# A shifted-window transformer block on one core: the three-column shift moves from the DMAs into GpSimd's copies

## The chip, the core and the metric

The kernel runs on one core of one Trainium2 chip. The metric is the device time of one execution in microseconds. The core's engines are TensorE (PE, with its weight loads as PEld), VectorE (DVE), ScalarE (ACT), GpSimd (POOL) and SyncE (SP, which here only issues DMAs); sixteen DMA engines move data between HBM and the on-chip buffer.

## The reference, cut to what matters

```python
B, C, H, W = x.shape                      # 16, 192, 56, 56, float32
x = jnp.transpose(x, (0, 2, 3, 1))
shortcut = x
xn = _ln(x, norm1_g, norm1_b)
xs = jnp.roll(xn, (-SHIFT, -SHIFT), axis=(1, 2))            # SHIFT = 3
xw = xs.reshape(B, H // WS, WS, W // WS, WS, C)             # WS = 7
xw = xw.transpose(0, 1, 3, 2, 4, 5).reshape(-1, N, C)       # N = 49 tokens
...                                       # qkv, scores + bias + mask, softmax, attention, projection
out = out.reshape(B, H // WS, W // WS, WS, WS, C).transpose(0, 1, 3, 2, 4, 5).reshape(B, H, W, C)
out = jnp.roll(out, (SHIFT, SHIFT), axis=(1, 2))
x = shortcut + out
h = _ln(x, norm2_g, norm2_b)
h = jax.nn.gelu(h @ fc1_w.T + fc1_b, approximate=False)     # 192 -> 768
x = x + (h @ fc2_w.T + fc2_b)                               # 768 -> 192
return jnp.transpose(x, (0, 3, 1, 2))
```

## The kernel before, in words

The image is cut into bands of seven rows (shifted down by three), each band into eight windows of 7x7 tokens. One *step* handles the same band of two images: 392 tokens of each. There are 64 steps (`PAIRS`): 56 plain ones, and 8 in which the band wraps round the lower edge and comes in two pieces. A step's input lies in three tiles, channels 0 to 127 of either image (`xa`) and channels 128 to 191 of both, one above the other (`xb`), each 7 rows of 56 columns.

SP (`moves`, `load`, `store`, lines 305 to 349) issues all transfers of x and of the output. The shift by three columns is made there: for every tile one DMA moves columns 3 to 55 to the front of the tile's rows (runs of 53 floats, 212 bytes), and another moves columns 0 to 2 to their end (runs of 12 bytes). That is 8 DMAs for a plain load or store and 16 for one at the edge. SP's loop is `load(s + 2)` once the window copies of step s are made, then `store(s - 2)` once its output tiles are written.

GpSimd (`to_windows`, line 1312) copies each tile from row order into token order, window by window (`xw_a`, `xw_b`); all three copies raise `xw_ready`, and TensorE's first transposes of the step (`to_tokens`, lines 393 to 405, called "xt") wait for the third. At the end `finish` (line 1331) adds the last bias and writes the token-ordered sum into `out_a`, `out_b` in row order. Between these, TensorE, VectorE and ScalarE do layer norm, the projections in split half precision (`five`, line 355, and the `weights_still` family), scores (L473), softmax, attention (L527) and the two layers of the MLP.

The work is software-pipelined by hand: iteration t of each engine's loop handles parts of steps t, t-1, t-2 and t-3 in one fixed order per engine. The order in PSUM's eight banks is the table `ORDER` (lines 200 to 211); `wait_bank` derives from it what TensorE must wait for. Nothing is scheduled at run time: each engine works through its list, so a late instruction delays all that stands behind it. In GpSimd's list the window copies stand behind `normalise(m, 5)` and `hidden_lo(r, 5)`, with `hidden_lo(r, 7)` ahead of the third; the three `finish` instructions stand ahead of `normalise(u, 0)` and `subtract_max(u, 2)`. VectorE's list of the first iterations also holds one-time work, among it `softmax_biases` (line 962), six additions of mask and position bias.

Of the kernel before, what the change touches and what calls it, by code (L numbers as in the profile page):

```python
# [29 lines left out]
B, C, H, W = 16, 192, 56, 56  # L30
WS, SHIFT, HEADS, HID = 7, 3, 6, 768
# [4 lines left out]
NW = W // WS  # L36
# [11 lines left out]
EARLY_LOADS, LATE_LOADS = 16 * 23, 16 * 11  # L48
PAIR_MOVES, EDGE_MOVES = 16 * 8, 16 * 16
WIDE = 512  # L50
CUT = W - SHIFT


def swin_block(nc, x, w_qk, w_v, w_proj, w_fc1, w_fc2, b_qk, b_v, b_proj, b_fc1, b_fc2,
# [4 lines left out]
    with ctx:  # L59
# [30 lines left out]
        score_bias = sb("score_bias", [128, 2, PH, T])  # L90


# [211 lines left out]
        def _(sp):  # L304
            def moves(tensor, a, b_, s):


                i, b = s // (B // 2), s % (B // 2) * 2
                bands = ((WS * i + SHIFT, WS, 0),) if i < ROWS - 1 else (
                    (WS * i + SHIFT, WS - SHIFT, 0), (0, SHIFT, WS - SHIFT))  # L310
                for par in range(2):
                    for row, rows, at in bands:
                        r = slice(at, at + rows)
                        for c0, c1, tile in ((0, CA, a[par]), (CA, C, b_[side(par)])):
                            image = tensor[b + par, c0:c1, row * W:(row + rows) * W].rearrange(
                                "c (r w) -> c r w", w=W)
                            yield image[:, :, SHIFT:W], tile[:, r, 0:CUT]
                            yield image[:, :, 0:SHIFT], tile[:, r, CUT:W]

# [600 lines left out]
        def _(dve):  # L920
# [131 lines left out]
            def queries_keys_lo(t, i):  # L1052
                if t == 0 and i == 3:
                    softmax_biases()
                hi, lo = ((q_hi, q_lo), (k_hi, k_lo))[i % 2]
                dve.wait_ge(qk_hi, 4 * t + i + 1)
                dve.scalar_tensor_tensor(lo[i // 2][:, :], bank("qk", i)[:, 0:T],
                                         bias[:, BQ + i % 2:BQ + i % 2 + 1], hi[i // 2][:, :],
                                         ALU.add, ALU.subtract).then_inc(qk_lo, 1)
# [17 lines left out]

            def biased(t, n):
                dve.wait_ge(s_full, 2 * PH * t + n // 2 * 2 + 2)
                wait(dve, p_exp, 2 * PH * t + n + 1 - PH)  # L1080
                dve.scalar_tensor_tensor(logits[:, n % PH, :], bank("s", n)[:, 0:T],  # L1081
                                         HD ** -0.5 / (QKV_SCALE * QKV_SCALE),
                                         score_bias[:, int(t >= PLAIN), TURN[n][1], :], ALU.mult,
                                         ALU.add).then_inc(s_biased, 1)
# [188 lines left out]
        def _(pool):  # L1273
# [28 lines left out]
            def contraction_weights():  # L1302
# [7 lines left out]
                                   ).then_inc(fc2_ready, 1)  # L1310

            def to_windows(t, i, slot):

# [4 lines left out]
                alone(pool, passed_pool)  # L1318
                pool.tensor_copy(xw[:, :].rearrange("p (w r c) -> p w r c", w=NW, c=WS),
                                 xs[:, :, :].rearrange("p r (w c) -> p w r c", c=WS)  # L1320
                                 ).then_inc(xw_ready, 1)

# [8 lines left out]
            def finish(m, i, slot):  # L1331
# [4 lines left out]
                wait(pool, out_stored[slot], moved(m - 2))  # L1336
                pool.tensor_tensor(dst[:, :, :].rearrange("p r (w c) -> p w r c", c=WS),
                                   x1[:, :].rearrange("p (w r c) -> p w r c", w=NW, c=WS),
                                   b_fc2_sb[:, part:part + 1].unsqueeze(2).unsqueeze(3)
                                   .to_broadcast([128, NW, WS, WS]), ALU.add).then_inc(out_ready, 1)  # L1340

# [145 lines left out]
```

## Time and profile before

| what | value |
|---|---|
| median of 3 runs | 3201.57 us (3196.55 to 3202.66) |
| the profiled execution's own time | 3226.94 us |
| its span, first to last instruction | 3225.1 us |
| mean granted TensorE clock | 0.983 of full speed |
| busy: PE, PEld | 2961.1 us (92%), 2056.0 us (64%) |
| busy: DVE, ACT, POOL | 2716.9 us (84%), 2207.5 us (68%), 1880.4 us (58%) |
| DMA queue q1 (SP's): packets, bytes, share of 16 engines | 708016, 78.95 MB, 30.0% |

Busy time counts what an engine executes; register, branch, semaphore and DMA-issuing instructions don't count. TensorE's two clock levels are 2.4 GHz (1.00 in the windows view) and 1.2 GHz (0.50). "issue" as the cause of an idle time means that the engine waited for nothing that the profile shows. The timeline merges neighbouring instructions of one kind, and "[3.07 <-issue]" at a row's end is the idle time before it with its cause.

### The profile page before, as it was taken

Reading aid. Unit: us, or ns where it says so; the run is one execution under the profiler, and the core shown is the slowest. Engines: PE = TensorE matmul, PEld = TensorE weight load, DVE = VectorE, ACT = ScalarE, POOL = GpSimd, SP = SyncE. Lnnn points to the kernel's source line nnn. Section 1 sums busy time; section 2 is a strip of 40 time slices with the busy share of each in tenths; the row PEclk is TensorE's granted clock in tenths of the full one; section 3 lists DMA queues with packets and bytes.
Section 4 is the critical chain, followed back from the end, with each engine's and each line's share of the span. In section 5 each row is a group of like instructions: output and inputs, shape, how many; then the busy total and the mean of one; then the engine's idle time right before and its main releaser. Section 6 shows DMA issues by size and latency. Waiting matters only on the chain.

```text
span 3225.1 us, 139592 instructions
## 1 busy us (share of the span) xinstructions
PE 2961.1 (92%) x56368; PEld 2056.0 (64%) x56368; DVE 2716.9 (84%) x7078; ACT 2207.5 (68%) x4478; POOL 1880.4 (58%) x2764
## 2 busy tenths in 40 slices
PE   4899999999999999999999999999999999999997
PEld 3666666666666666666666666666666666666664
DVE  5788888888888888888888888888888888888885
ACT  2676676676676776776766766766766767667763
POOL 3465665565565565565655655655655656566554
PEclk8899999999999999999999999999999999999998
DMA  3043342342331442342432333423324423322101
GB/s 62 10 33 25 25 33 24 27 32 20 31 33 18 33 33 18 33 29 22 33 27 24 33 24 26 33 22 29 33 20 30 30 21 33 27 24 33 25 11 24
DMA packets 711397, 88.55 MB, mean 27 GB/s; under 512 B 709488, under 2 KB 710320, under 8 KB 710768
## 3 DMA queue, kind: packets, MB, share of 16 engines
q1 hardware_dynamic: 708016, 78.95, 30.0%
q8 instruction: 461, 7.55, 1.0%
q14 instruction: 168, 1.38, 0.2%
q10 hardware_dynamic: 2752, 0.67, 0.1%
HBM read 41.01 MB, written 38.54 MB: 25 GB/s over the span
## 4 chain that ended last, share of the span: by engine, by line
PE 42%; DVE 33%; issue 12%; ACT 7%; POOL 4%; another core or an unknown queue 1%; ACTq 1%; DVEq 0%; DMA 0%; POOLq 0%
PE ps L355 22%; PE ps L572 6%; DVE h_lo L1117 5%; DVE h_hi L1112 4%; DVE stats L986 4%; DVE row_max L1088 3%; PE ps L404 3%; PE ps L473 3%; DVE logits L1081 2%; PE ps L527 2%; PE ps L504 2%; DVE v_lo L1073 2%; POOL rstd L1288 2%; ACT x L797 2%; PE ps L419 2%
## 5 line engine op out<-in xcount | busy, mean ns | idle before, releaser
L1351 POOL TENSOR_TENSOR logits<-logits,row_max 128x392 f32<-128x392 f32 x384 | 354.3, 936 | 319.7 <-DVE row_max L1088 300.8
L808 ACT ACTIVATE gelu<-ps,bias 128x392 f32<-128x392 f32 x768 | 430.2, 590 | 116.4 <-PE ps L355 112.3
L1359 POOL TENSOR_TENSOR probs<-expd,row_inv 128x392 f32<-128x392 f32 x384 | 332.4, 866 | 302.3 <-DVE row_inv L1098 289.7
L730 ACT ACTIVATE xn_tok<-ps,shift,rstd 98x192 f32<-98x192 f32 x512 | 234.1, 511 | 340.0 <-POOL shift L1291 338.4
L1345 POOL TENSOR_TENSOR h_lo<-gelu,h_hi 128x392 f16<-128x392 f32 x384 | 385.3, 1009 | 51.0 <-DVE h_hi L1112 48.3
L1284 POOL TENSOR_TENSOR var<-mv,eps_sb 98x4 f32<-98x4 f32 x256 | 51.7, 202 | 607.1 <-DVE mv L994 603.0
L1112 DVE CAST h_hi<-gelu 128x392 f16<-128x392 f32 x768 | 340.0, 456 | 3.8 <-ACT gelu L808 3.6
L986 DVE BATCH_NORM_STATS2 stats<-ps 98x6 f32<-98x192 f32 x1024 | 305.9, 353 | 7.6 <-PE ps L405 2.3
L1117 DVE TENSOR_TENSOR h_lo<-gelu,h_hi 128x392 f16<-128x392 f32 x384 | 310.3, 821 | 0.1
L1288 POOL TENSOR_TENSOR rstd<-var,power_sb 98x4 f32<-98x4 f32 x256 | 258.8, 1011 | 20.0
L1081 DVE SCALAR_TENSOR_TENSOR logits<-ps,score_bias 128x392 f32<-128x392 f32 x384 | 209.7, 561 | 67.3 <-PE ps L473 35.8
L355 PE MATMUL ps<-x2a_hi,wa_hi 128*128 128x392 f16 x768 | 255.9, 333 | 9.9 <-issue 3.4
L504 PE MATMUL ps<-ident_sb,probs 128*128 128x128 f32 x1536 | 255.9, 283 | 6.5 <-DVE xna_lo L1039 2.6
L355 PE MATMUL ps<-x,wb_lo 128*128 128x392 f16 x768 | 255.1, 332 | 2.1 <-issue 2.1
L355 PE MATMUL ps<-x,wb_hi 128*128 128x392 f16 x768 | 255.2, 332 | 1.6 <-issue 1.6
L355 PE MATMUL ps<-x2a_hi,wa_lo 128*128 128x392 f16 x768 | 255.0, 332 | 1.6 <-issue 1.5
L355 PE MATMUL ps<-x2a_lo,wa_hi 128*128 128x392 f16 x768 | 255.0, 332 | 1.5 <-issue 1.3
L572 PE MATMUL ps<-h_hi,w_hi 128*128 128x392 f16 x768 | 252.4, 329 | 2.4 <-issue 0.7
L572 PE MATMUL ps<-h_hi,w_lo 128*128 128x392 f16 x768 | 252.6, 329 | 0.0
L572 PE MATMUL ps<-h_lo,w_hi 128*128 128x392 f16 x768 | 252.6, 329 | 0.0
L1014 DVE TENSOR_TENSOR pt_lo_sb<-ps,pt_hi_sb 128x294 f16<-128x294 f32 x512 | 217.3, 456 | 38.4 <-ACT pt_hi_sb L744 35.1
L815 ACT ACTIVATE expd<-logits 128x392 f32<-128x392 f32 x384 | 204.8, 534 | 58.8 <-POOL logits L1351 57.1
(168 smaller groups left out, 9949.9 us busy)
## 6 DMA issues: line engine op xcount, KB each, us to landing
xa<-in_x SPq DMA_DIRECT2D x112, 185.5 KB
out_dram<-out_a SPq DMA_DIRECT2D x112, 185.5 KB
xb<-in_x SPq DMA_DIRECT2D x112, 92.8 KB
out_dram<-out_b SPq DMA_DIRECT2D x112, 92.8 KB
xa<-in_x SPq DMA_DIRECT2D x112, 10.5 KB
xb<-in_x SPq DMA_DIRECT2D x112, 5.2 KB
out_dram<-out_a SPq DMA_DIRECT2D x112, 10.5 KB
out_dram<-out_b SPq DMA_DIRECT2D x112, 5.2 KB
```

What stands on the lines that cost most here:

```text
L355: last = nc.tensor.matmul(dst, lhs, rhs, start=n == 0, stop=n == 4)
L504: last = nc.tensor.transpose(bank("pt", i)[:, 128 * p:128 * p + 128], probs[:, par, p, g], ident_sb[:, :])
L572: last = nc.tensor.matmul(bank("r", par)[:, 0:T], w2[:, cols], hh[par][:, j, :], start=j == 0 and n == 0, stop=j == HT - 1 and n == 2)
L808: act.activation(gelu[:, j, :], bank("f", i)[:, 0:T], ACT.Gelu, bias=bias[:, BF1 + j:BF1 + j + 1], scale=1.0 / W_SCALE).then_inc(gelu_done, 1)
L986: last = dve.bn_stats(stats[0:TG, 2 * g + par, :], bank(name, g)[0:TG, C * par:C * par + C])
L1081: dve.scalar_tensor_tensor(logits[:, n % PH, :], bank("s", n)[:, 0:T], HD ** -0.5 / (QKV_SCALE * QKV_SCALE), score_bias[:, int(t >= PLAIN) ...
L1112: dve.tensor_copy(h_hi[par][:, j, :], gelu[:, j, :]).then_inc(hh_done, 1)
L1117: dve.tensor_tensor(h_lo[par][:, j, :], gelu[:, j, :], h_hi[par][:, j, :], ALU.subtract).then_inc(h_even, 1)
L1288: pool.tensor_tensor(rstd[cols], var[cols], power_sb[consts], ALU.pow).then_inc(chain, 1)
L1345: pool.tensor_tensor(h_lo[par][:, j, :], gelu[:, j, :], h_hi[par][:, j, :], ALU.subtract).then_inc(h_odd, 1)
L1351: pool.tensor_tensor(rows, rows, row_max[:, n, :].unsqueeze(2) .to_broadcast([128, NW, N]), ALU.subtract).then_inc(s_shifted, 1)
L1359: pool.tensor_tensor(probs[:, par, p].rearrange("p g b n -> p (g b) n")[:, :, 0:N], expd[:, n % PH, :].rearrange("p (w n) -> p w n", n=N), ...
```

## The change

A tile is now one DMA of whole image rows: a contiguous run of 7 x 56 floats per channel, 1568 bytes (at the edge two runs, of 4 and of 3 rows). The number of DMAs per step halves. Tiles therefore hold image columns 0 to 55 in their own order, and GpSimd makes the shift: `pieces` yields three pairs of views for a tile, the first seven windows (columns 3 to 51), the first four columns of the last window (columns 52 to 55), and its last three (columns 0 to 2). `to_windows` makes three copies instead of one, `finish` three additions instead of one. The semaphore is raised by the third of each. Apart from this, `softmax_biases` moves in VectorE's list, from `queries_keys_lo(0, 3)` to `biased(0, 0)`.

```diff
-PAIR_MOVES, EDGE_MOVES = 16 * 8, 16 * 16
+PAIR_MOVES, EDGE_MOVES = 16 * 4, 16 * 8
-CUT = W - SHIFT
+FULL, LAST = W - WS, W - (WS - SHIFT)
...
                         for c0, c1, tile in ((0, CA, a[par]), (CA, C, b_[side(par)])):
-                            image = tensor[b + par, c0:c1, row * W:(row + rows) * W].rearrange(
-                                "c (r w) -> c r w", w=W)
-                            yield image[:, :, SHIFT:W], tile[:, r, 0:CUT]
-                            yield image[:, :, 0:SHIFT], tile[:, r, CUT:W]
+                            yield (tensor[b + par, c0:c1, row * W:(row + rows) * W],
+                                   tile[:, r, :].rearrange("c r w -> c (r w)"))
...
             def queries_keys_lo(t, i):
-                if t == 0 and i == 3:
-                    softmax_biases()
...
             def biased(t, n):
+                if t == 0 and n == 0:
+                    softmax_biases()
...
+            def pieces(wins, rows):
+                wins = wins[:, :].rearrange("p (w r c) -> p w r c", w=NW, c=WS)
+                yield (wins[:, 0:NW - 1], rows[:, :, SHIFT:SHIFT + FULL]
+                       .rearrange("p r (w c) -> p w r c", c=WS))
+                yield (wins[:, NW - 1:NW, :, 0:WS - SHIFT], rows[:, :, LAST:W].unsqueeze(1))
+                yield (wins[:, NW - 1:NW, :, WS - SHIFT:WS], rows[:, :, 0:SHIFT].unsqueeze(1))
...
             def to_windows(t, i, slot):
...
-                pool.tensor_copy(xw[:, :].rearrange("p (w r c) -> p w r c", w=NW, c=WS),
-                                 xs[:, :, :].rearrange("p r (w c) -> p w r c", c=WS)
-                                 ).then_inc(xw_ready, 1)
+                for wins, cols in pieces(xw, xs):
+                    last = pool.tensor_copy(wins, cols)
+                last.then_inc(xw_ready, 1)
...
             def finish(m, i, slot):
...
-                pool.tensor_tensor(dst[:, :, :].rearrange("p r (w c) -> p w r c", c=WS),
-                                   x1[:, :].rearrange("p (w r c) -> p w r c", w=NW, c=WS),
-                                   b_fc2_sb[:, part:part + 1].unsqueeze(2).unsqueeze(3)
-                                   .to_broadcast([128, NW, WS, WS]), ALU.add).then_inc(out_ready, 1)
+                for wins, cols in pieces(x1, dst):
+                    last = pool.tensor_tensor(cols, wins, b_fc2_sb[:, part:part + 1].unsqueeze(2)
+                                              .unsqueeze(3).to_broadcast(list(wins.shape)), ALU.add)
+                last.then_inc(out_ready, 1)
```

GpSimd's list around the window copies of one step, before (its names leave buffer numbers out; `h_lo` is `hidden_lo`, `probs` is `normalise`, `var` opens `inverse_deviation`):

```order
L1359 TENSOR_TENSOR probs<-expd,row_inv 128x8x49 x2
L1345 TENSOR_TENSOR h_lo<-gelu,h_hi 128x392
L1319 COPY xw_a<-xa 128x392 x2
L1345 TENSOR_TENSOR h_lo<-gelu,h_hi 128x392
L1319 COPY xw_b<-xb 128x392
L1284 TENSOR_TENSOR var<-mv,eps_sb 98x4
```

And with the change:

```order
L1364 TENSOR_TENSOR probs<-expd,row_inv 128x8x49 x2
L1350 TENSOR_TENSOR h_lo<-gelu,h_hi 128x392
L1325 COPY xw_a<-xa 128x343
L1325 COPY xw_a<-xa 128x7x4
L1325 COPY xw_a<-xa 128x7x3
L1325 COPY xw_a<-xa 128x343
L1325 COPY xw_a<-xa 128x7x4
L1325 COPY xw_a<-xa 128x7x3
L1350 TENSOR_TENSOR h_lo<-gelu,h_hi 128x392
L1325 COPY xw_b<-xb 128x343
L1325 COPY xw_b<-xb 128x7x4
L1325 COPY xw_b<-xb 128x7x3
```

Six copies of 28 and 21 elements a partition are new between `normalise` and the end of the third tile; nothing else changed places.

SP's list for the store of one step and the load of another, before:

```order
L326 DMA out_dram<-out_a 128x7x53
L326 DMA out_dram<-out_a 128x7x3
L326 DMA out_dram<-out_b 64x7x53
L326 DMA out_dram<-out_b 64x7x3
```

which comes twice (for the two images), followed by the same with `xa<-in_x` and `xb<-in_x`. With the change the whole store and the whole load are:

```order
L322 DMA out_dram<-out_a 128x392
L322 DMA out_dram<-out_b 64x392
L322 DMA out_dram<-out_a 128x392
L322 DMA out_dram<-out_b 64x392
L318 DMA xa<-in_x 128x392
L318 DMA xb<-in_x 64x392
L318 DMA xa<-in_x 128x392
L318 DMA xb<-in_x 64x392
```

Sixteen issues have become eight, and each partition's data is one run.

VectorE's list in iterations 0 and 1, before:

```order
L1057 SCALAR_TENSOR_TENSOR q_lo<-ps,bias,q_hi 128x392
L966 TENSOR_TENSOR score_bias<-mask_sb,rpb_sb 128x392 x6
L1057 SCALAR_TENSOR_TENSOR k_lo<-ps,bias,k_hi 128x392
L1073 TENSOR_TENSOR v_lo<-ps,v_hi 128x384 x2
L986 BN_STATS stats<-ps 98x6 x4
L994 BN_AGGR mv<-stats 98x2 x4
L1081 SCALAR_TENSOR_TENSOR logits<-ps,score_bias 128x392 x2
```

And with the change:

```order
L1051 SCALAR_TENSOR_TENSOR k_lo<-ps,bias,k_hi 128x392
L1067 TENSOR_TENSOR v_lo<-ps,v_hi 128x384 x2
L982 BN_STATS stats<-ps 98x6 x4
L990 BN_AGGR mv<-stats 98x2 x4
L962 TENSOR_TENSOR score_bias<-mask_sb,rpb_sb 128x392 x6
L1077 SCALAR_TENSOR_TENSOR logits<-ps,score_bias 128x392 x2
```

The six additions now stand behind the first statistics of step 1, directly ahead of the first scores.

## Rows read from the trace of the kernel before

**Rows 1.** DMA queues, whole span: packets, MB, share of 16 engines

```profile
q1 hardware_dynamic: 708016, 78.95, 30.0%
q8 instruction: 461, 7.55, 1.0%
```

**Rows 2.** Waits, whole span: us in total, times, longest us

```profile
PE ps L355 <- DVE k_lo L1057: 57.8, 47, 1.9
...
PE ps L527 <- issue: 36.9, 18, 3.6
```

**Rows 3.** Timeline of PE: start, us, what, idle before with its cause

```profile
1502.69 0.23 PE L527 MATMUL ps<-pt_hi_sb,v_hi 49*32 49x49 f16 x3 [3.07 <-issue]
```

**Rows 4.** DMA queues in 1491 to 1500 us

```profile
DMA packets 5402, 0.60 MB, mean 67 GB/s; under 512 B 5402, under 2 KB 5402, under 8 KB 5402
...
q1 hardware_dynamic: 5402, 0.60, 110.5%
```

**Rows 5.** DMA queues in 1500 to 1503 us

```profile
q8 instruction: 1, 0.02, 1.9%
```

**Rows 6.** Windows: us, busy (instructions) by engine, PE clock, DMA share, GB/s

```profile
1502.70:1508.90 6.20, 6.20 (x31) 3.24 (x32) 3.77 (x11) 3.17 (x5) 1.06 (x2) 0.50 0.01 3
```

**Rows 7.** Timeline of POOL: the last output tile of a step, five steps

```profile
165.15 0.84 POOL L1337 TENSOR_TENSOR out_b<-x_b,b_fc_sb 128x392 f32<-128x392 f32 x1
...
1484.57 0.84 POOL L1337 TENSOR_TENSOR out_b<-x_b,b_fc_sb 128x392 f32<-128x392 f32 x1
...
1536.65 0.84 POOL L1337 TENSOR_TENSOR out_b<-x_b,b_fc_sb 128x392 f32<-128x392 f32 x1
...
1584.87 0.84 POOL L1337 TENSOR_TENSOR out_b<-x_b,b_fc_sb 128x392 f32<-128x392 f32 x1
...
3004.39 0.84 POOL L1337 TENSOR_TENSOR out_b<-x_b,b_fc_sb 128x392 f32<-128x392 f32 x1
```

**Rows 8.** Timeline, third window copy (POOL) and first transposes behind it (PE)

```profile
1562.30 0.67 POOL L1319 COPY xw_b<-xb 128x392 f32<-128x392 f32 x1
1563.93 0.38 PE L404 MATMUL ps<-ident_sb,xw_a 128*98 128x128 f32 x2
...
10.91 0.54 POOL L1319 COPY xw_b<-xb 128x392 f32<-128x392 f32 x1
11.59 0.63 PE L404 MATMUL ps<-ident_sb,xw_a 128*98 128x128 f32 x2 [11.59 <-POOL xw_b L1319]
```

**Rows 9.** Timeline of POOL, short instructions

```profile
0.76 0.10 POOL L1275 MEMSET power_sb<- 128x4 f32 x1
0.79 0.10 POOL L1276 MEMSET minus_sb<- 128x4 f32 x1
...
1522.46 0.20 POOL L1284 TENSOR_TENSOR var<-mv,eps_sb 98x4 f32<-98x4 f32 x1 [9.68 <-DVE mv L994]
1522.61 0.20 POOL L1285 TENSOR_TENSOR shift<-mv,minus_sb 98x4 f32<-98x4 f32 x1
1522.89 1.02 POOL L1288 TENSOR_TENSOR rstd<-var,power_sb 98x4 f32<-98x4 f32 x1
```

**Rows 10.** Groups of POOL: count, busy us, mean ns, idle before

```profile
L1319 POOL COPY xw_a<-xa 128x392 f32<-128x392 f32 x128 | 65.0, 536 | 6.4 <-DMA xb<-in_x 6.4
...
L1307 POOL CAST w_hi<-stage 128x1152 f16<-128x1152 f32 x1 | 1.1, 1144 | 0.1
```

**Rows 11.** Timeline of POOL behind the output tiles of a step

```profile
1540.26 1.64 POOL L1351 TENSOR_TENSOR logits<-logits,row_max 128x392 f32<-128x392 f32 x2 [1.97 <-DVE row_max L1088]
```

**Rows 12.** Timeline of SP's queue: the last store, first and last issue

```profile
3213.20 0.93 SPq L326 DMA_DIRECT2D out_dram<-out_a  x2
...
3221.63 1.26 SPq L326 DMA_DIRECT2D out_dram<-out_b  x2
```

**Rows 13.** Chain that ended last, and VectorE's timeline, in the first iterations

```profile
14.29 4.93 DMA bias_in<-in_b_fc
...
42.97 2.94 DVE L966 TENSOR_TENSOR score_bias<-mask_sb,rpb_sb 128x392 f32<-128x392 f32 x6
```

## The prediction

> **What bounds the kernel now.** TensorE is busy for 92% of the span and VectorE for 84%. The chain of waits passes back and forth between them, 42% on PE and 33% on DVE, with 12% "issue". So no engine is far behind, and whatever holds TensorE for a microsecond is nearly all paid. I read the views in this order. The queue totals first: SP's DMAs move 708016 packets in 30.0% of the sixteen engines' time, while 461 instruction packets of 16 KB arrive on a queue of their own [rows 1]. Packets of 212 and 12 bytes make that large count. Then the waits: TensorE idles for 36.9 us in 18 waits ahead of L527 with "issue" as their cause, the longest 3.6 us [rows 2]. L527 is attention's product, long runs of very short matmuls.
>
> The timeline shows one such wait: at 1499.6 us, in the middle of an attention group where the code has no wait, TensorE stands for 3.07 us [rows 3]. The DMA view shows why I think so. From 1491 to 1500 us a load of x keeps the DMA engines more than full (110.5%) with 5402 packets, all under 512 bytes, and not one instruction packet arrives among them [rows 4], though on the mean one is fetched every 7.0 us (3225 / 461). The next comes after 1500 us [rows 5], and TensorE starts again at 1502.7. Behind the stall the granted clock is at the lower of its two levels, 0.50, for 6.2 us [rows 6], in which TensorE does 3.1 us less work than it would at the upper.
>
> The price is best read as a whole. From the last output tile of step 0 to that of step 58 there are 58 intervals [rows 7] (its first and last row, of 59 in all): 2839.2 us, mean 48.95. Eleven, about every fifth, last 50.1 to 52.9 us and sum to 564.6; the other 47 have a mean of 48.4. The interval with the shown stall lasts 52.08, the next 48.22 [rows 7].
>
> **The change part by part.**
>
> *The transfers.* A plain load or store moves the same 602 KB with 4 issues and 384 packets instead of 8 issues and 5376 packets. A packet of 1568 bytes isn't in this trace, but the burst before was held by the count, not by the bytes: 67 GB/s at over 100% [rows 4]. With 14 times fewer packets I expect a load or store to be over in 3 to 5 us, with the engines no longer full, where now the load alone fills more than nine, so the instruction packets are no longer held up. Then the eleven long intervals shrink to the others' mean: 564.6 - 11 x 48.4 = **-32 us**. Bounds: nothing, if the stall has another cause; and -61 us, if the small delays in the other intervals are of the same kind and all 58 come down to 47.9, near the shortest (2839.2 - 58 x 47.9). I take -32, since it counts only intervals in which a long stall was seen. When the stall goes, the wait for k_lo that stands in most iterations (57.8 us in 47 waits, 1.2 each) [rows 2] is next; the mean of 48.4 already contains it.
>
> The Trainium skill, *Runtime: NRT & Kernel Launch*, section *Instruction fetch mechanics*, says that instructions come in 16 KiB blocks by DMA and that the cost of crossing a block is mostly hidden. The size agrees with this trace (7.55 MB in 461 packets). By the second half the term would be zero instead of -32 us, and it is the second rival below.
>
> *The window copies.* Each step gets six more instructions on GpSimd ahead of TensorE's first transposes. The elements stay the same, so what is added is the fixed cost. At 1562.3 us the third copy begins and lasts 0.67; the transposes start at 1563.93, 0.96 behind its end [rows 8]. In the first iteration, where TensorE did wait for that copy, it started 0.14 behind its end [rows 8]. So there is a cover of 0.96 - 0.14 = 0.82 us. In the steps without a long stall it is nearly the same. GpSimd stands in a dense block there, so its delay adds up. For the fixed cost of one short instruction the nearest rows are two: additions of 4 elements, back to back, start 0.15 us apart [rows 9]; and copies of 392 and 1152 elements of 536 and 1144 ns [rows 10], whose line has a slope of 0.80 ns per element and an intercept of 0.22 us, of which about 0.03 overlaps, as the memsets do [rows 9]. I take 0.17, between 0.15 and 0.19. Six of them are 1.02 us, 0.20 more than the cover, and about 60 steps pay it: **+12 us**. Bounds: memsets of 4 elements start 0.03 us apart [rows 9], six are 0.18 us and stay hidden, 0; and 0.28 us, the distance from an addition to the dependent one behind it [rows 9], gives 1.68 - 0.82 = 0.86 us, +52 us. The delay would be paid in full because TensorE's place is on the chain and the next VectorE work waits for it.
>
> The Trainium skill, *GPSIMD Engine Reference*, section *2.1 Instruction dispatch*, puts the dispatcher of each GpSimd core at tens of cycles per instruction at 1.2 GHz. As an estimate from that page, 50 cycles are 0.04 us and six instructions stay under the cover: the sum would be 12 us lower. The additions' 0.15 us [rows 9] disagrees, and the measured row is what I use.
>
> *The output tiles.* Six more short additions, 6 x 0.17 = 1.0 us a step, stand ahead of `normalise` and `subtract_max`. The latter had waited 1.97 us for VectorE [rows 11], so 0.9 us of cover is left: 0 us. If it were gone, each step would pay the excess. Stores leave 1.0 us later, and their buffers are wanted two steps on, so nothing waits. In the last step only the third tile's two extra additions count, +0.3.
>
> *SP's queue.* In steady state SP waits for GpSimd most of the time and half as many issues cost nobody anything. At the end they do: from the last output tile the sixteen issues take from 3213.20 to 3221.63 + 1.26 = 3222.89, 9.7 us [rows 12]. Eight take half, -4.8; with the +0.3 that is **-4.5 us**. Bounds: -2, if an issue of a whole tile costs more, and -6.
>
> *The start.* VectorE's first weight work waits 4.93 us for the last small load behind its issue [rows 13], beside x's full bursts; up to 2 us of that may go. The mask additions take 2.94 us [rows 13] and now stand directly ahead of the first scores instead of ahead of k_lo; what was delayed by them comes up to 2.94 us sooner and the scores up to as much later. I take -1 for the one and +1 for the other, **0**, bounds -3 and +3.
>
> Sum against the profiled execution: -32 + 12 - 4.5 + 0 = -24.5 us, 3226.94 to 3202.4. The median of the runs, 3201.57, lies 25.4 us (0.8%) lower than that execution. I apply the difference unchanged: 3201.57 - 24.5 = 3177.1. It is open whether the runs without profiling stall as often; if less, the gain is smaller.
>
> **The rivals.** A difference under 0.2%, 6.4 us, can't be told from none here.
>
> 1. *The pieces are almost free* (0.03 us each, as memsets). For it: they need no result of each other. Against it: no instruction with an input starts closer than 0.15 us [rows 9]. -32 - 4.5 = 3165. Chance 0.23.
> 2. *The stalls stay.* The fetch would be late by its own rule and the burst chance company; the stall comes with some regularity, about every fifth step, and in this reading the block's place in the program decides alone. Against it: rows 4 and 5. Then +12 - 4.5 = +7.5: 3209, slower. The page on the runtime points the same way. Chance 0.12.
> 3. *GpSimd becomes what TensorE waits for.* The place is the wait of L404 for the third window copy. At 0.28 us a piece the sum is -32 + 52 - 4.5 = +15.5: 3217, slower. It decides from (0.82 + (36.5 + 6.4) / 60) / 6 = 0.26 us a piece. Against it: independent additions at 0.15. Chance 0.10.
> 4. *The small delays go too* (-61 instead of -32): 3148. Chance 0.05. In each interval something of TensorE's idle time is "issue", but little of it is long.
>
> **How the numbers follow.** Forecast 0.50, rivals 0.23, 0.12, 0.10, 0.05. The predicted time is the forecast's, 3177. The range goes from 3155, under rival 1 with its start bound and a part of rival 4's gain, to 3212, over rival 2 and into rival 3. Faster by over 0.2% (under 3195.2): nearly all of the forecast (0.47), rivals 1 and 4 (0.28), a part of rival 3 (0.01): 0.76. Slower (over 3208.0): most of rivals 2 and 3, 0.15. Between them 0.09.
>
> **What the changed profile would show.** SP's queue with about 50,000 packets and a share under 10%; bursts of 3 to 5 us a step; no idle time of 2 to 4 us with cause "issue" ahead of L527, and no half clock behind it; intervals between last output tiles of 48.4 to 48.7 us throughout. The copies of 28 and 21 elements start 0.15 to 0.19 us apart, and TensorE's L404 shows a short wait on POOL's xw_b, 0.2 us in most steps. Behind the last output tile 4.8 us of issues. I am wrong if stalls stay though the bursts are short, if the pieces start over 0.26 us apart, or if the copies' delay is not paid because TensorE comes late to L404 for another reason.

## The result, and the profile after

| | before | changed |
|---|---|---|
| median of 4 runs on one chip | 3200.72 us (3196.55 to 3202.66) | 3161.84 us (3157.69 to 3166.16) |
| profiled execution, its span | 3226.94, 3225.1 us | 3166.16, 3164.4 us |
| mean granted TensorE clock | 0.983 | 0.985 |

The ratio is 0.988 (95% interval 0.9863 to 0.9897): 39 us faster. The forecast was 3177 us, 24.5 us faster, so the direction and the range held, and the forecast stood 15 us too high. The traces differ by 60.7 us of span, since the profiled execution of before was 26 us slower than the median of its runs and that of the change 4 us slower. So what follows is read from a trace of before that holds some 20 us more than a usual run.

The queues after (the page's third part; packets, MB, share of sixteen engines):

```profile
q1 hardware_dynamic: 65968, 78.92, 8.7%
q8 instruction: 461, 7.55, 1.0%
```

The same bytes now move in 11 times fewer packets. The waits after, us in total, times, longest:

```profile
PE ps L351 <- DVE k_lo L1051: 67.2, 51, 1.6
...
PE ps L523 <- issue: 26.2, 13, 2.6
PE ps L469 <- issue: 12.4, 63, 0.5
PE ps L400 <- POOL xw_b L1325: 9.2, 1, 9.2
```

L523 is the attention product, which was L527. Its stalls were to vanish; they went from 36.9 us in 18 waits [rows 2] to 26.2 in 13. The wait for the window copies (L400) is only the one at the start. One of the remaining stalls in PE's timeline of the change:

```profile
1476.17 0.19 PE L523 MATMUL ps<-pt_hi_sb,v_hi 49*32 49x49 f16 x1
1478.95 0.20 PE L523 MATMUL ps<-pt_hi_sb,v_hi 49*32 49x49 f16 x3 [2.59 <-issue]
```

It looks like the one of before [rows 3]: in the middle of an attention group. But the windows view shows no transfer of x beside it (us, busy time and instructions by engine, PE clock, DMA share, GB/s; first the stall, then what follows):

```profile
1476.20:1478.90 2.70, 0.17 (x25) 0.06 (x8) 2.70 (x5) 1.34 (x3) 2.40 (x3) 1.00 0.00 0
1479.00:1485.00 6.00, 6.00 (x86) 3.95 (x86) 4.32 (x12) 4.39 (x8) 2.22 (x4) 1.00 0.01 3
```

The DMA share is 0.00. One packet of instructions does stand there (DMA view, 1476 to 1478.95 us):

```profile
q8 instruction: 1, 0.02, 2.7%
```

It starts at 1476.17, as TensorE stops, lands at 1477.45, and TensorE goes on at 1478.95. The clock stays at the upper level, 1.00, behind this stall, where before it stood at 0.50 [rows 6]; but this one is an exception. The trace of the change has twelve such stalls of 1.7 to 2.6 us, and behind ten of them the clock falls to 0.50 for 3 to 7 us.

POOL's timeline gives the intervals between last output tiles (three pieces merged in one row, first and last row of the 59 and one pair between):

```profile
168.38 1.13 POOL L1343 TENSOR_TENSOR out_b<-x_b,b_fc_sb 128x343 f32<-128x343 f32 x3
...
1462.12 1.13 POOL L1343 TENSOR_TENSOR out_b<-x_b,b_fc_sb 128x343 f32<-128x343 f32 x3
...
1510.58 1.12 POOL L1343 TENSOR_TENSOR out_b<-x_b,b_fc_sb 128x343 f32<-128x343 f32 x3
...
2948.27 1.12 POOL L1343 TENSOR_TENSOR out_b<-x_b,b_fc_sb 128x343 f32<-128x343 f32 x3
```

58 intervals sum to 2779.9 us, against 2839.2 [rows 7]. To compare the two I call an interval long from 1.2 us above the median of its kernel. Before: 45 normal ones with a mean of 48.33, and 13 long ones. After: 48 with a mean of 47.53, and 10 long ones of 48.9 to 51.2. These ten are the ones whose stall has the lower clock behind it; the shown stall's interval, 1462.12 to 1510.58, is 48.46 and isn't long. So the 59.3 us are 58 x 0.80 = 46.4 us in *every* interval, and only 12.9 us less in the excess of the long ones (36.1 before, 23.2 after).

Where a normal interval loses its 0.8 us shows in the timelines of the scores, L473 before and L469 after, 5 us behind the last output tile. Before (that tile is the one at 1584.87 [rows 7]):

```profile
1590.45 0.21 PE L473 MATMUL ps<-k_hi,q_hi 32*49 32x49 f16 x4 [0.24 <-issue]
...
1591.14 0.23 PE L473 MATMUL ps<-k_hi,q_hi 32*49 32x49 f16 x4
1591.19 0.28 PE L473 MATMUL ps<-k_lo,q_hi 32*49 32x49 f16 x4
1591.30 0.47 PE L473 MATMUL ps<-k_hi,q_lo 32*49 32x49 f16 x4
1591.59 0.23 PE L473 MATMUL ps<-k_hi,q_hi 32*49 32x49 f16 x4
1591.63 0.40 PE L473 MATMUL ps<-k_lo,q_hi 32*49 32x49 f16 x4
1592.21 0.34 PE L473 MATMUL ps<-k_hi,q_lo 32*49 32x49 f16 x4 [0.18 <-issue]
1592.48 0.34 PE L355 MATMUL ps<-x2a_hi,wa_hi 128*128 128x392 f16 x1
```

After:

```profile
1562.96 0.21 PE L469 MATMUL ps<-k_hi,q_hi 32*49 32x49 f16 x4 [0.18 <-issue]
...
1563.63 0.21 PE L469 MATMUL ps<-k_hi,q_hi 32*49 32x49 f16 x4
1563.66 0.21 PE L469 MATMUL ps<-k_lo,q_hi 32*49 32x49 f16 x4
1563.69 0.21 PE L469 MATMUL ps<-k_hi,q_lo 32*49 32x49 f16 x4
1563.84 0.34 PE L351 MATMUL ps<-x2a_hi,wa_hi 128*128 128x392 f16 x1
```

After, groups of four start some 0.03 us apart and the 24 rows of this piece take 0.88 us (1562.96 to 1563.84). Before, they start up to 0.6 us apart towards the end and the same piece takes 2.03 us (1590.45 to 1592.48). The windows view of the two (DMA share and GB/s are the last two numbers) shows a burst beside both, and the one of the change moves over five times as many bytes a second:

```profile
1590.45:1592.48 2.03, 1.80 (x96) 1.35 (x97) 1.80 (x6) 2.00 (x3) 1.00 (x2) 1.00 1.66 53
1562.96:1563.84 0.88, 0.88 (x97) 0.84 (x97) 0.88 (x4) 0.86 (x2) 0.00 (x0) 1.00 0.89 295
```

The waits view hardly lists it, because the gaps are short or lie inside a merged row; the group view does. The scores' groups, busy us and mean ns of one, before:

```profile
L473 PE MATMUL ps<-k_hi,q_lo 32*49 32x49 f16 x6144 | 192.7, 187 | 7.5 <-issue 6.2
L473 PE MATMUL ps<-k_lo,q_hi 32*49 32x49 f16 x6144 | 185.6, 185 | 0.3 <-issue 0.3
L473 PE MATMUL ps<-k_hi,q_hi 32*49 32x49 f16 x6144 | 183.8, 188 | 13.8 <-issue 11.7 <-ACT xna_hi L768 1.9
```

And after:

```profile
L469 PE MATMUL ps<-k_hi,q_lo 32*49 32x49 f16 x6144 | 172.3, 186 | 1.0 <-issue 0.8
L469 PE MATMUL ps<-k_hi,q_hi 32*49 32x49 f16 x6144 | 171.8, 188 | 13.9 <-issue 11.7 <-ACT xna_hi L764 2.2
L469 PE MATMUL ps<-k_lo,q_hi 32*49 32x49 f16 x6144 | 170.5, 185 | 0.0
```

A single matmul takes as long as before, but the groups cover 514.6 us instead of 562.1: in before the pipelined matmuls lie further apart, and a busy TensorE does less.

The other terms, after. Window copies and TensorE's first transposes behind them (timeline):

```profile
1535.51 0.78 POOL L1325 COPY xw_b<-xb 128x343 f32<-128x343 f32 x3
1536.42 0.21 PEld L400 LDWEIGHTS ps<-ident_sb,xw_a 128*98 128x98 f32 x2
1536.51 0.38 PE L400 MATMUL ps<-ident_sb,xw_a 128*98 128x128 f32 x2
```

From the end of the copies to L400 there are 0.21 us (median of all steps), where before there were 0.97. The six pieces took 0.76 us of the cover, 0.127 each, and TensorE waits for the copies in no step but the first. And SP's last store, first and last issue:

```profile
3157.90 0.34 SPq L322 DMA_DIRECT2D out_dram<-out_a  x1
...
3161.71 0.47 SPq L322 DMA_DIRECT2D out_dram<-out_b  x1
```

4.3 us of issues instead of 9.7 [rows 12].

### The profile page after: what moved, and what is told of

Read it like the earlier page. It is cut to its first block, busy times and chain, and to the rows that moved or that the text cites. A ratio compares the mean times of both kernels' runs of the same rounds, so it can differ in the third digit from the quotient of the medians.

```text
span 3164.4 us, 139784 instructions
## 1 busy us (share of the span) xinstructions
PE 2924.4 (92%) x56368; PEld 2032.9 (64%) x56368; DVE 2720.1 (86%) x7078; ACT 2199.9 (70%) x4478; POOL 1974.1 (62%) x3532
## 4 chain that ended last, share of the span: by engine, by line
PE 47%; DVE 29%; issue 12%; ACT 8%; POOL 4%; ACTq 1%; DVEq 0%; DMA 0%; POOLq 0%
PE ps L351 26%; PE ps L568 6%; DVE h_lo L1113 5%; DVE stats L982 4%; DVE h_hi L1108 3%; PE ps L400 3%; PE ps L500 3%; PE ps L415 3%; DVE row_max L1084 2%; PE ps L523 2%; DVE v_lo L1067 2%; PE ps L469 2%; POOL rstd L1284 2%; ACT x L793 2%; DVE logits L1077 2%
## 5 line engine op out<-in xcount | busy, mean ns | idle before, releaser
L1108 DVE CAST h_hi<-gelu 128x392 f16<-128x392 f32 x768 | 355.5, 476 | 6.3 <-ACT gelu L804 6.1
L1113 DVE TENSOR_TENSOR h_lo<-gelu,h_hi 128x392 f16<-128x392 f32 x384 | 295.3, 782 | 0.1
L351 PE MATMUL ps<-x2a_hi,wa_hi 128*128 128x392 f16 x768 | 255.7, 333 | 8.1 <-ACT x2a_hi L796 2.2
L351 PE MATMUL ps<-x2a_hi,wa_lo 128*128 128x392 f16 x768 | 254.3, 331 | 0.6 <-issue 0.6
L351 PE MATMUL ps<-x2a_lo,wa_hi 128*128 128x392 f16 x768 | 254.8, 332 | 0.0
L351 PE MATMUL ps<-x,wb_hi 128*128 128x392 f16 x768 | 254.1, 331 | 0.6 <-issue 0.6
L351 PE MATMUL ps<-x,wb_lo 128*128 128x392 f16 x768 | 254.0, 331 | 0.1
L726 ACT ACTIVATE x_tok<-ps,shift,rstd 98x192 f32<-98x192 f32 x512 | 221.7, 498 | 21.3 <-POOL shift L1287 21.3
```

The lines of the kernel that those rows point to most:

```text
L351: last = nc.tensor.matmul(dst, lhs, rhs, start=n == 0, stop=n == 4)
L726: act.activation(tok[0:TG, g, cols], bank(name, g)[0:TG, cols], ID, bias=shift[0:TG, i:i + 1], scale=rstd[0:TG, i:i + 1]).then_inc(done, 1)
L1108: dve.tensor_copy(h_hi[par][:, j, :], gelu[:, j, :]).then_inc(hh_done, 1)
L1113: dve.tensor_tensor(h_lo[par][:, j, :], gelu[:, j, :], h_hi[par][:, j, :], ALU.subtract).then_inc(h_even, 1)
```

## The experiments

Theory A: short packets beside TensorE's groups of short matmuls slow these groups, in every step, and the change gains by that alone. Theory B: the long stalls come from the program's own layout. The instruction queue moves 461 packets of 16 KB, and TensorE's list has 118057 instructions in the trace, 461 x 256 = 118016: so a packet is 256 of its instructions. A step has 1843, that is 7.2 packets, and a packet's border comes back to the same place every fifth step. Counting the records of TensorE, each of the twelve stalls of the change stands in front of a record whose number leaves 193 or 194 when divided by 256.

They are also the same twelve records in before (8385, 17602, 26817 and so on to 109762), and TensorE is late at these records in all twelve kernels of the table below. In each of these 144 cases it goes on 1.2 to 1.6 us after the block's instruction packet has landed. In the change the 458 borders from the second on are reached 3.7 us after that landing on the median and never less than 1.2. So a long stall is a wait for the next 256 instructions. The transfers change only its length: on the mean 2.65 us in before and 2.17 in the change. There the packet starts 0.16 us behind TensorE's stop, here 0.39 ahead of it.

All kernels with the interval statistics (normal: mean of the intervals that are not long; scores: from 0.09 us behind the start of the shown piece of L469, over the rest of that piece to the fifth matmul of L351 behind it, mean of normal steps):

| kernel | packets of a plain transfer | median us | ratio to before, interval | normal, us | scores, us | long |
|---|---|---|---|---|---|---|
| before | 5376 (212, 12 bytes) | 3201, 3193, 3190 | | 48.33 | 2.25 | 13 |
| changed | 384 (1568) | 3161.84 | 0.988, 0.9863 to 0.9897 | 47.53 | 1.52 | 10 |
| one_copy | 384 | 3164.57 | 0.9885, 0.9869 to 0.9902 | 47.56 | 1.51 | 10 |
| split_dma | 5376 (212, 12) | 3194.85 | 0.9978, 0.9964 to 0.9991 | 47.87 | 1.85 | 10 |
| before_early | 5376 (212, 12) | 3191.81 | 0.997, 0.9959 to 0.9981 | 47.98 | 2.09 | 11 |
| after_early | 384 | 3162.74 | 0.9877, 0.9861 to 0.9893 | 47.59 | 1.49 | 7 |
| before_quiet | 5376 (212, 12) | 3176.71 | 0.9954, 0.994 to 0.9969 | 47.60 | 1.43 | 11 |
| after_quiet | 384 | 3160.50 | 0.9899, 0.9881 to 0.9917 | 47.56 | 1.45 | 8 |
| rows224 | 2688 (224) | 3159.58 | 0.9904, 0.9889 to 0.992 | 47.57 | 1.60 | 9 |
| two_long | 768 (1344, 224) | 3162.25 | 0.9906, 0.9889 to 0.9922 | 47.59 | 1.57 | 6 |
| halves112 | 5376 (112) | 3183.06 | 0.9977, 0.9965 to 0.9989 | 47.82 | 1.82 | 8 |
| split_store | 384 in, 5376 out | 3176.97 | 0.9957, 0.9943 to 0.9971 | 47.83 | 1.83 | 4 |

Before was run beside each of three sets and took 3201 us (beside split_dma, one_copy and the early ones), 3193 (the quiet ones, rows224, two_long) and 3190 (halves112, split_store and the pads); kernels with 384 to 2688 packets took 3160 to 3165 in the first two. So a few us between sets belong to the chips. Intervals come from one trace each. The change itself ran in none of these sets, so kernels of different sets are compared by their ratios to before.

### split_dma: the short packets back, the copies kept

```diff
-yield (tensor[b + par, c0:c1, row * W:(row + rows) * W],
-       tile[:, r, :].rearrange("c r w -> c (r w)"))
+yield image[:, :, SHIFT:W], tile[:, r, SHIFT:W]
+yield image[:, :, 0:SHIFT], tile[:, r, 0:SHIFT]
```

> The changed kernel with one thing undone: every tile is again moved by two DMAs with runs of 212 and 12 bytes (columns 3 to 55 and 0 to 2), but unshifted, so GpSimd's three pieces per tile stay. Theory A (TensorE's instruction blocks arrive late beside bursts of short packets, and that costs every step about 0.6 us in the short matmuls at 6 to 7 us behind the last output tile, and more in every fifth step): the time goes back to 3195 to 3210 us. Rival B (the gain came from something else, the order of the mask work or of GpSimd's list): it stays within 5 us of 3162.

3194.85 us, 33 us slower than the change, most of its gain undone. The normal intervals are 0.34 us longer (58 x 0.34 = 20 us), and long ones are as many as in the change, ten. So the packets carry the gain, and most of it not through the long stalls. The stalls do take part: TensorE's idle time ahead of the attention product is back from 26.2 us to what it was in before (waits):

```profile
PE ps L525 <- issue: 38.6, 20, 3.1
```

The scores come back by half only, 1.85 us against 2.25. Some of the difference may lie in before's slow trace; this was not settled.

### one_copy: the extra pieces taken out

The kernel leaves out the shift by three columns: each tile is copied, and each output tile added, in one instruction.

```diff
-yield (wins[:, 0:NW - 1], rows[:, :, SHIFT:SHIFT + FULL] ...)
-yield (wins[:, NW - 1:NW, :, 0:WS - SHIFT], ...)
-yield (wins[:, NW - 1:NW, :, WS - SHIFT:WS], ...)
+yield (wins[:, :] ..., rows[:, :, :] ...)
```

> The changed kernel with one copy and one addition per tile instead of three: it leaves out the shift by three columns. If the pieces delay TensorE, as forecast (+12 us), the time falls to about 3150 us. If they stay under the cover of 0.82 us (the trace of the changed kernel shows the third copy's end 0.21 us ahead of the transposes in most steps instead of 0.97, so six pieces took 0.76 us), it stays within 3 us of 3162.

3164.57 us: as the change. The twelve instructions that the change adds to a step on GpSimd cost nothing that can be measured.

### before_early and after_early: the same packets at another time

The load is issued as soon as its buffer is free, the store one turn of the loop later.

```diff
-            for s in range(PAIRS + 2):
+            for s in range(PAIRS + 3):
...
-                if s >= 2:
-                    sp.wait_ge(out_ready, 3 * (s - 2) + 3)
-                    store(s - 2)
+                if s >= 3:
+                    sp.wait_ge(out_ready, 3 * (s - 3) + 3)
+                    store(s - 3)
```

> The kernel before with one edit in SP's loop: a step's load is issued as soon as its buffer is free, some 27 us behind the last output tile, and no longer behind the store of an earlier step; the 5376 short packets are the same. Theory A: the load no longer falls on the short matmuls of scores and attention at 5 to 16 us, but on the contraction's long matmuls; the store still ends at about 7 us. Most of the gain comes without any change of the packets: 3165 to 3185 us. Rival B, or a theory that short packets cost by their number wherever they lie: 3195 to 3205 us.

> The changed kernel with the same edit in SP's loop. Theory A: its bursts are over in 5 us and hit little, so the place of the load matters little: 3155 to 3165 us. If the long waits of every fifth step (2.2 us, 11 of them left) come from the load's burst, which now ends before them, nothing changes for them either way.

3191.81 against 3201.21 beside it (ratio 0.997), and 3162.74. Before gains 9 us and misses the 3165 to 3185 expected of theory A; the change gains nothing. The stretch of the scores in before_early is still slow (2.09 us), because the store burst still starts with the output tile. What the load's new place took away is 10.6 us at the attention product, 26.3 us against 36.9 [rows 2]:

```profile
PE ps L527 <- issue: 26.3, 15, 2.6
```

So the load's burst did lengthen the long stalls, as the prediction had it, by about 10 us.

### before_quiet and after_quiet: the bursts moved away from the scores

```diff
                 if s + 2 < PAIRS:
                     sp.wait_ge(xw_ready, 3 * s + 3)
+                    if s >= 2:
+                        sp.wait_ge(pj_full, 3 * (s - 2) + 3)
                     load(s + 2)
+                if s >= 3:
+                    sp.wait_ge(out_ready, 3 * (s - 3) + 3)
+                    sp.wait_ge(s_full, 2 * PH * min(s, PAIRS))
+                    store(s - 3)
```

> The kernel before, its short packets unchanged, with waits in SP's loop that keep both transfers off TensorE's short matmuls: the store begins when the last scores are done (about 7 us behind the last output tile) and lasts 6 to 7 us, the load begins when the projection is done (about 36 us) and lasts 7 to 9. In the trace of the kernel before, TensorE lost 0.4 us in the scores at 5 to 7 us and some at attention at 14. Theory A (only short matmuls beside a burst suffer): the normal intervals shrink from 48.3 to about 47.6 us and the time to 3162 to 3175. Theory C (short packets cost TensorE wherever they lie, since instruction blocks come late in any stretch): 3185 to 3195, as in the run with the early load.

> The changed kernel with the same two waits. Theory A: there is little left to win, 3155 to 3162 us. The waits of every fifth step stay in any case, as no x transfer lies beside them in the changed kernel.

This is the clearest run for theory A, though its time lies 2 us above the expected range. before_quiet has all the packets of before, its DMAs and its single copies; only SP's order and two waits differ, so that a store starts about 7 us and a load about 36 us behind the last output tile. The piece of the scores that took 2.03 us above takes 0.88 in each of the 58 steps; in before it took 0.88 to 2.43 and more than 1.1 in 51 of them. Late instruction packets can't be the reason for this, since a border comes back to one place only every fifth step. Its score groups:

```profile
L476 PE MATMUL ps<-k_hi,q_hi 32*49 32x49 f16 x6144 | 170.6, 187 | 13.5 <-issue 11.5 <-ACT xna_hi L771 1.9
L476 PE MATMUL ps<-k_hi,q_lo 32*49 32x49 f16 x6144 | 169.9, 186 | 0.0
L476 PE MATMUL ps<-k_lo,q_hi 32*49 32x49 f16 x6144 | 169.3, 185 | 0.0
```

509.8 us, below even the change's 514.6, and the normal interval is 47.60, where the change has 47.53. It is 3176.71 us, 16 us faster than before beside it and 16 slower than after_quiet. By the traces most of the second 16 us are in the long intervals: the 58 intervals sum to 2789.7 against 2776.2 in after_quiet, and 10.9 of these 13.5 us are excess of the long ones. The long stalls stay (11). The store's burst now reaches the attention product instead, and the waits show it:

```profile
PE ps L530 <- issue: 47.7, 67, 3.1
PE ps L358 <- DVE k_lo L1060: 28.8, 43, 1.4
```

The first had been 36.9 us, and the second, the wait for k_lo behind attention, 57.8 [rows 2]. My reading, not tested by a run of its own, is that a delay ahead of that wait is mostly taken up by it, while one in the scores is paid.

### rows224, two_long, halves112, split_store: how short, how many, which direction

rows224 gives the tiles a pitch of 60 columns, so that each image row is a packet; two_long cuts each tile into six rows and one (8 DMAs); halves112 cuts each row into two of 28 columns; split_store cuts the stores alone as before does.

```diff
-        xa = [[sb(f"xa{i}{j}", [CA, WS, W]) for j in range(2)] for i in range(2)]
+        xa = [[sb(f"xa{i}{j}", [CA, WS, 60]) for j in range(2)] for i in range(2)]
...
+for r0, r1 in ((0, rows - 1), (rows - 1, rows)):
+    yield (tensor[b + par, c0:c1, (row + r0) * W:(row + r1) * W], ...)
...
+yield image[:, :, 0:W // 2], tile[:, r, 0:W // 2]
+yield image[:, :, W // 2:W], tile[:, r, W // 2:W]
```

> The changed kernel with tiles of row pitch 60, so that each DMA moves seven runs of 224 bytes per channel instead of one of 1568: 4 DMAs a step and 2688 packets instead of 384, and none of 12 bytes. If the number of packets is what costs, it lies half way between the changed kernel and the one with split DMAs (3162 and 3195): 3172 to 3185 us. If the 12-byte packets (or a DMA's issue) cost, it stays within 5 us of 3162; if every run under 512 bytes costs, near 3190.

> The changed kernel with each tile moved by two DMAs, rows 0 to 5 and row 6: 8 issues a step as before the change, but 768 packets of 1344 and 224 bytes. If packets cost and issues don't, except at the end where eight more issues take about 4.8 us: 3165 to 3170 us. If issues cost in every step: 3180 or more.

> The changed kernel with each tile moved by two DMAs of 28 columns each: 5376 packets of 112 bytes a step, 8 DMAs, none of 12 bytes. If the number of packets costs (5376 with 12-byte ones among them: 3195; 2688: 3160): about 3185 to 3200 us, normal intervals 47.8 to 48.0. If it is the 12-byte packets: 3158 to 3168 us, normal intervals 47.55 to 47.6.

> The changed kernel with only the stores cut into runs of 212 and 12 bytes (loads stay whole rows). If the store's short packets cost what both together cost (33 us, 3195), because they stand beside the scores' short matmuls 5 to 8 us behind the output tile: 3185 to 3195 us, normal intervals near 47.8. If the load's are the costly ones: 3160 to 3170 us.

Seven times as many packets of 224 bytes cost nothing (3159.58, under the 3172 to 3185 expected if their number counted), and twice as many DMAs cost nothing (3162.25). halves112, without any packet of 12 bytes, takes 3183.06, 2 us under the range expected if the number counts, and its ratio is 0.9977, the same as split_dma's 0.9978:

```profile
L471 PE MATMUL ps<-k_hi,q_lo 32*49 32x49 f16 x6144 | 181.8, 187 | 1.9 <-issue 1.8
L471 PE MATMUL ps<-k_lo,q_hi 32*49 32x49 f16 x6144 | 177.8, 185 | 0.0
L471 PE MATMUL ps<-k_hi,q_hi 32*49 32x49 f16 x6144 | 176.4, 188 | 13.8 <-issue 11.6 <-ACT xna_hi L766 2.2
```

536.0 us, between 514.6 and 562.1. So it isn't the 12-byte packets. Between 2688 packets of 224 bytes and 5376 of 112 the price sets in; the runs don't part length from number. Stores alone carry most of the effect (0.9957; normal 47.83 and scores 1.83 as with both), since it is the store's burst that meets the scores. The time, 3176.97, fell between the two expected ranges; it has the fewest long intervals of all, four.

### pad_clear and pad_hit: where the blocks begin

```diff
+            def pads(count):
+                for _ in range(count):
+                    pe.sem_inc(padding, 1)
...
             pe.wait_ge(psum_clear, 1)
+            pads(216)
...
+                    pads(pad)
                     last = nc.tensor.matmul(dst, lhs, rhs, start=n == 0, stop=n == 4)
...
+                            pads(3 if 6 * j + 2 * n + par < 27 else 2)
                             last = nc.tensor.matmul(bank("r", 2)[side(par), 0:T], w2[:, cols],
```

pad_hit has pads(60) at the start instead of 216.

> The changed kernel with 205 semaphore increments more per step on TensorE's queue, spread one to three ahead of the long matmuls of the projections and of the MLP, so that a step has 2048 instructions, eight blocks of 256, instead of 1843, and with a start at which each step has its block boundaries where the steps without a long stall had theirs (one lies 20 matmuls into the first of three attention groups). No transfer and no matmul differs. Theory (the 1.7 to 2.8 us stalls stand at a block boundary that falls late in three attention groups that run on without a pause, so that the next block is not there yet): no interval between last output tiles is long, normal intervals stay near 47.5 to 47.6 us, the ten long ones (some 2.2 us each) go: 3138 to 3145 us, if the increments cost nothing; each 0.1 us a step that they cost adds 6.4 us. Rival (the long stalls come from transfers or from a pattern of the other engines every fifth step): ten long intervals stay, 3160 us or more.

> The same as pad_clear but with 60 instead of 216 increments ahead of the first step, so that every step has a block boundary 25 matmuls into the third of the attention groups, where the long stalls of the changed kernel stand. Theory: nearly all of the 58 intervals are long, by 1.7 to 2.8 us against those of pad_clear, so 100 to 150 us slower than pad_clear: 3240 to 3295 us. Rival: no difference between the two, since they have the same work and the same transfers.

The times missed by far: 3976.84 and 3909.61 us (ratios 1.2466 and 1.2254). The increments are not free. In pad_clear the waits say where they cost (L589 is `contract_b`, with two or three ahead of each matmul):

```profile
PEld ps L589 <- issue: 694.4, 2277, 0.5
```

That is 0.11 us an increment (99 in each of 64 steps). One increment ahead of each matmul of the contraction's other part (L576) costs nothing: on the median the matmuls start 0.17 us apart, as in the change. The expected 100 to 150 us between the two did not come, pad_hit is even 67 us faster. The *places* of the stalls can be read all the same. In pad_clear the waits of PE are, among others,

```profile
PE ps L378 <- issue: 42.1, 43, 1.4
```

with no row of L530 and "issue", the attention product; and in pad_hit

```profile
PE ps L530 <- issue: 49.4, 59, 1.3
```

with no row of L378 and "issue". A stall ahead of attention's matmuls now stands in 59 places, once a step and not every fifth, only because 156 instructions fewer stand ahead of the first step. Its timeline has the same picture as the change's:

```profile
1210.16 0.19 PE L530 MATMUL ps<-pt_hi_sb,v_hi 49*32 49x49 f16 x1
1211.42 0.10 PEld L530 LDWEIGHTS ps<-pt_hi_sb,v_hi 49*32 49x32 f16 x3 [1.17 <-issue]
1211.42 0.20 PE L530 MATMUL ps<-pt_hi_sb,v_hi 49*32 49x49 f16 x3 [1.07 <-issue]
```

In pad_clear it went to L378 (`weights_still_64`), where that kernel has a block border 2 matmuls into a group. In both kernels TensorE goes on 1.2 to 1.5 us after an instruction packet has landed. So the place of the long stalls is set by the 256-instruction blocks: shown. Their length was 0.5 to 1.3 us in pad_hit (0.8 on the mean) and 1.7 to 2.6 in the change; what a kernel without them would take was not shown, since the padding costs more than it could save.

## Why the prediction was right and where not

- **The transfers, -32 us by the long stalls: this step failed.** The load beside one stall [rows 3, 4] was taken for its whole cause, and it was the cause of the smaller part of its length. The stalls stayed, at the same twelve records and with x's queue quiet, and pad_hit moved them by the program's layout alone. Their excess fell by 12.9 us, not 32, and part of that may be the slow profiled execution of before. What is left of the mechanism is shown by two runs: before_early takes 10.6 us off the idle time at the attention product, and split_dma puts 12.4 back on. So rival 2 was right that the stalls stay and that the place in the program decides where, but not that the burst was mere company.
- **The small delays, counted at nothing: 46 us in the trace.** Rival 4 had the mechanism and got 0.05. They lay in the score groups beside the store's burst and hardly showed as idle time with a cause. split_dma brings 20 of the 46 us back, before_quiet takes 42 (58 x 0.73) away from before without touching the packets. Rows 7 had the hint: I took the normal intervals' mean for a floor, though a normal interval, too, has a burst of 5376 packets in it. Rival 4's own bound, 47.9 as "near the shortest", was misread as well: ten intervals of before were shorter, the shortest 47.46, and the normal ones of the change have 47.53.
- **The window copies, +12 us: mis-sized.** A piece costs 0.127 us instead of 0.17, six are 0.76 us, just inside the cover of 0.82. No step pays. one_copy confirms it: 0 us.
- **The output tiles, 0: right.** The additions take 0.86 us more a step (3.30 against 2.44 from the first to the last, median), and one_copy, without them, is no faster. **SP's queue, -4.5: right**, -5.2 from the last output tile to the end in the trace.
- **The start, 0: +3.2 us in the trace** (168.38 against 165.15 for step 0's last output tile [rows 7]), just past the bound. x arrives 2.4 us sooner (the first L400 at 9.20 instead of 11.59 [rows 8]), but the mask additions now end at 50.76, directly ahead of the first logits at 50.79, which had started at 49.26. That move alone doesn't explain it: split_dma, rows224 and two_long have it too, and their first last output tile comes at 163.55, 163.41 and 162.37. The cause stays open.
- **From the trace to the runs.** The terms of the trace sum to -12.9 - 46.4 + 3.2 - 5.2 = -61.3, and the last five steps add 0.5, against 60.7 of span; the medians differ by 39. I carried the difference over unchanged and noted that the gain is smaller if the runs stall less. It was smaller; whether by fewer stalls isn't shown. Two errors, too large a gain from stalls and a cost where there was none, and one omission partly cancelled. That 3177 came within 15 us of the time was therefore luck in good part; that shorter bursts would make the kernel faster was not, though the main way they do it was not the forecast's.
- The Trainium skill's *Runtime: NRT & Kernel Launch*, section *Instruction fetch mechanics*, calls the cost of a block border mostly hidden. The runs here agree for most of the 461 borders, but not for the one in 36 (7.2 a step, one long stall in five steps) that falls late in three short-matmul groups without a pause: there 1.7 to 2.6 us each.

## What to carry to other kernels

A stall that recurs with a fixed period in steps, at the same instruction, should first be laid against the length of the instruction list; a transfer that stands beside one of them may lengthen it without being its cause, so look whether the stall comes back at the same place without one. The instruction queue's own packets, in the DMA view of a window around the stall, show what it waited for. To find what short packets cost, compare groups of short matmuls by the time from their first to their last start, in steps with and without a burst beside them: the waits view can't show a slower pipeline. If the packets can't be made longer, the burst can be moved: two waits on SP recovered 16 us here, without a change to any transfer.

## What the runs showed of the hardware

- Bursts of 5376 packets of 212 and 12 or of 112 bytes slow TensorE's short matmuls (scores 1.8 to 2.25 us instead of 1.5), while 2688 packets of 224 bytes do hardly (1.60). The late packets of 256 instructions are not the reason, since 51 of 58 steps are slow and the borders come to one place only every fifth step. What is held up instead is open: no run parted it.
- At 256-instruction borders TensorE stood still 1.7 to 2.6 us inside groups of short matmuls in the change, though each instruction packet took only 0.9 to 1.8 us in that trace and x's queue was idle. In all twelve kernels of the table it went on 1.2 to 1.6 us after the packet had landed, at the same twelve records, and in the change no border was crossed sooner than 1.2 us after its packet's landing (median 3.7). In the change that packet started 0.2 to 0.5 us ahead of TensorE's stop, and the one before it some 8 to 11 us earlier.
- A semaphore increment in TensorE's list costs about 0.11 us where two or three stand ahead of each matmul (694.4 us for 99 a step), and nothing where one does. In the change, matmuls of 392 columns start 0.17 us apart.
- Independent copies of 21 and 28 elements on GpSimd cost 0.127 us each, although a single one is recorded with 0.20.
